# The mask under the local attention scores: copied into the score banks by ScalarE, not multiplied in by TensorE

**Profile.** The page is one execution under the profiler, slowest core; times in us unless marked ns, Lnnn a source line. Parts: engine busy times, 40 slices in busy tenths (PEclk is TensorE's granted clock), DMA queues, the critical chain, the costliest instruction groups (busy, mean ns, idle before and its releaser), DMA issues. The chain is left out here.

```text
span 2013.4 us, 81419 instructions
## 1 busy us (share of the span) xinstructions
PE 1873.9 (93%) x31919; PEld 1279.2 (64%) x32022; DVE 1400.1 (70%) x3018; ACT 1456.3 (72%) x2920; POOL 1525.5 (76%) x795
## 2 busy tenths in 40 slices
PE   7898657899999998999998999999999989999997
PEld 4666424566666665666665666666666656666665
DVE  3578545677777776777776777776777767777764
ACT  4567648877777776777776777777777767877763
POOL 2379769787888887788887888877888868888850
PEclk8889669999999999999999999999999999999998
DMA  3600001010112101021110121011120100111010
GB/s 97 171 1 1 1 21 42 21 43 24 31 34 77 42 21 44 24 74 42 26 41 22 43 66 53 22 30 38 28 89 24 43 23 24 53 32 43 24 43 22
DMA packets 50259, 80.39 MB, mean 40 GB/s; under 512 B 13211, under 2 KB 35533, under 8 KB 49101
## 3 DMA queue, kind: packets, MB, share of 16 engines
q1 hardware_dynamic: 49181, 73.95, 13.2%
q10 hardware_dynamic: 528, 1.05, 0.2%
q0 software_dynamic: 160, 0.00, 0.0%
HBM read 23.48 MB, written 3.57 MB: 13 GB/s over the span
## 5 line engine op out<-in xcount | busy, mean ns | idle before, releaser
L1225 POOL TENSOR_TENSOR rot<-raw,tab 128x1024 f32<-128x1024 f32 x192 | 453.3, 2361 | 289.7 <-DVE raw L1306 286.4
L1631 PE MATMUL ps_l<-wqkv,xT 128*128 (+1 forms) x1152 | 595.9, 620 | 21.1 <-issue 12.1
L1227 POOL TENSOR_TENSOR raw<-raw,tab 128x1024 f32<-128x1024 f32 x192 | 453.1, 2360 | 15.1
L1277 DVE TENSOR_REDUCE ps_l<-sq 128x8 f32<-128x512 f32 x384 | 258.1, 689 | 179.6 <-ACT sq L1474 179.3
L1474 ACT ACTIVATE sq<-ps_l 128x512 f32<-128x512 f32 x384 | 228.3, 595 | 121.2 <-PE ps_l L1631 120.1
L1631 PEld LDWEIGHTS ps_l<-wqkv,xT 128*128 128x128 f32 x1152 | 188.1, 193 | 132.9 <-issue 61.7
L1639 PEld LDWEIGHTS ps_l<-ident,rot 128*128 128x128 f32 x1536 | 178.7, 142 | 115.7 <-issue 93.1
L1639 PE MATMUL ps_l<-ident,rot 128*128 128x128 f32 x1536 | 229.8, 278 | 21.7 <-ACT raw L1480 10.0
L1306 DVE TENSOR_TENSOR raw<-raw,ps_l 128x1024 f32<-128x1024 f32 x192 | 229.1, 1214 | 10.5 <-issue 8.9
L1480 ACT ACTIVATE raw<-ps_l 128x512 f32<-128x512 f32 x384 | 229.1, 597 | 6.5 <-POOL rot L1233 6.5
L1232 POOL TENSOR_TENSOR rot<-rot,raw 128x1024 f32<-128x1024 f32 x96 | 226.4, 2359 | 7.5
(11 more groups left out here) (227 smaller groups left out, 3440.9 us busy)
## 6 DMA issues: line engine op xcount, KB each, us to landing
vs<-v_l SPq DMA_DIRECT2D x48, 390.0 KB, 4.0
vs<-v_l SPq DMA_DIRECT2D x120, 130.0 KB, 3.4
vs<-v_l SPq DMA_DIRECT2D x48, 260.0 KB, 4.1
wqkv<-in_wqkv SPq DMA_DIRECT2D x6, 1536.0 KB, 6.8
lwo<-in_lwo SPq DMA_DIRECT2D x48, 64.0 KB, 2.4
vw_flat<-vw_rows SPq DMA_DIRECT2D x4, 616.0 KB
vw<-vw_flat SPq DMA_DIRECT2D x4, 576.0 KB, 4.3
lw<-in_w SPq DMA_DIRECT2D x6, 341.0 KB
```

The lines of the kernel that those rows point to most:

```text
L1225: pool.tensor_tensor(w, r, tab[:, u, 2 * k, t:t + 1, :].broadcast_to([P, HEADS, DH]), ALU.mult).then_inc(rot_step, 1)
L1227: pool.tensor_tensor(r, r, tab[:, u, 2 * k + 1, t:t + 1, :].broadcast_to([P, HEADS, DH]), ALU.mult).then_inc(rot_step, 1)
L1277: dve.tensor_reduce(n2[:, t, 8 * j:8 * j + 8], sq[:, i % NSQ, :].rearrange("p (h d) -> p h d", d=DH), X_AXIS, ALU.add).then_inc(n2_done, 1)
L1631: pe.matmul(ring("project", t, j), xT[:, b, c0:c0 + P], w, start=True, stop=True).then_inc(proj_made if j < 4 else values_projected[t], 1)
```

**Old kernel.**

| What | before |
|---|---|
| median time | 2013.15 us (3 runs, 2012.2 to 2014.13) |
| the profiled execution: its time, its span | 2015.22 us, 2013.4 us |
| PE busy | 1873.9 us, 93% |
| PEld busy | 1279.2 us, 64% |
| POOL busy | 1525.5 us, 76% |
| ACT busy | 1456.3 us, 72% |
| DVE busy | 1400.1 us, 70% |

**Task.**

```python
def local_attention(q, k, v):            # after l2norm, gains and rotary tables
    ...
    mask = (it < jb) | (it > jb + w) | (jb == -1)
    sim = jnp.einsum('bhwie,bhwje->bhwij', bq, bk2) * QK_SCALE
    sim = jnp.where(mask, -jnp.finfo(sim.dtype).max, sim)
    attn = jax.nn.softmax(sim, -1)
    out = jnp.einsum('bhwij,bhwje->bhwie', attn, bv2)
...
# one layer: x = attn_layer(x) + x; x = ffn_layer(x) + x  (LayerNorm, gated GELU)
```

**Patch.** ACT gets a new piece, `mask_scores(s)`, that copies the mask table (bf16) into the score bank of step s. It waits until the step before last has been shifted out of that bank. `score` waits for both copies of its pair, and its products accumulate on them. Before the loop PE opens the two score banks once with a product each. The lists of PE, ACT and DVE are in a new order, and the ring's with them; between them the same pieces run as before, save for the masks.

```diff
@@ scalar @@
+            def mask_scores(l, b, u, s):
+
+                q = STEPS * half(l, b, u) + s
+                if isinstance(q, int) and q < 2:
+                    act.wait_ge(scores_open, 1)
+                later(act, shifted, q - 1)
+                act.activation(ps[:, PB_S + s % 2, :], wmask[:, u, :, :].rearrange("p w j -> p (w j)"), ACT.Copy).then_inc(masked, 1)
+
@@ tensor, score @@
                 if part == 0:
-                    if isinstance(h, int) and h == 0 and g2 == 0:
-                        pe.wait_ge(set_done, SET)
                     if g2 == 0:
                         pe.wait_ge(qk_out, 8 * h + 8)
                         if u == 1:
                             pe.wait_ge(k_before, B * l + b + 1)
-                    later(pe, shifted, q)
-                    for par in range(2):
-                        pe.matmul(ps[:, PB_S + par, :], ident_bf[:, :], wmask[:, u, :, :].rearrange("p w j -> p (w j)"), start=True, stop=False,
-                                  skip_group_check=True)
+                    pe.wait_ge(masked, q + 2)
+                    pe.sem_inc(score_begins, 1)
@@ tensor, ahead of the loop @@
+            pe.wait_ge(set_done, SET)
+            for par in range(2):
+                last = pe.matmul(ps[:, PB_S + par, :], ident_bf[:, :], wmask[:, 0, :, :].rearrange("p w j -> p (w j)"), start=True, stop=True)
+            last.then_inc(scores_open, 1)
             all_halves(pe, 5, work)
```

More of the change, by code:

```diff
@@ L968, in local_layers @@
         BANKS = 3
[L971 to L978, removed]
+        RING = [("project", 1, 5), ("project", 0, 0), ("xn",), ("qk", 0, 0), ("p", 3), ("gates_0_1",),
+                ("project", 0, 4), ("gate_2_value_0",), ("project", 0, 5), ("values_1_2",), ("qk", 0, 1),
+                ("project", 0, 1), ("project", 0, 2), ("project", 0, 3), ("qk", 0, 2), ("second_layer",), ("o", 2),
[3 rows of a table added]
+        BEHIND = [2, 0, 4, 1, 3, 4, 2, 4, 2, 4, 1, 0, 0, 0, 1, 4, 3, 2, 0, 1, 1, 0, 3, 2, 1, 0, 0, 3, 2, 1, 1, 1, 3,
+                  2, 2]
         def ring(*product):
@@ L1034, in local_layers @@
         v_moved = [sem("v_moved_first"), sem("v_moved_second")]
-        scores, mx_done, shifted, expd, rden_done = (
-            sem(n) for n in ("scores", "mx_done", "shifted", "expd", "rden_done"))
+        masked, scores, mx_done, shifted, expd, rden_done = (
+            sem(n) for n in ("masked", "scores", "mx_done", "shifted", "expd", "rden_done"))
         p_turned, p_out, pv_made, o_out, o_turned, oT_out = (
@@ L1043, in local_layers @@
             sem(n) for n in ("gates_made", "gate_2_made", "values_made", "gated", "hid_ready", "y_made"))
-        gate_begins, weigh_begins, aggr_begins, affine_begins = (
-            sem(n) for n in ("gate_begins", "weigh_begins", "aggr_begins", "affine_begins"))
-        f_turned, f_done, stored = sem("f_turned"), sem("f_done"), sem("stored")
+        gate_begins, score_begins, weigh_begins, aggr_begins, affine_begins = (
+            sem(n) for n in ("gate_begins", "score_begins", "weigh_begins", "aggr_begins", "affine_begins"))
+        scores_open, f_turned, f_done, stored = sem("scores_open"), sem("f_turned"), sem("f_done"), sem("stored")
         OUT = ((0, 8, 0), (8, 6, 2), (14, 2, 0))
@@ L1425, in work @@
                 run = at_half(halves)
+                run(4, take_o, 3)
+                run(1, inverse_norms, 0)
                 run(1, scale, 0, 0)
                 run(1, scale, 0, 1)
-                run(2, take_v, 0, 5)
-                run(3, take_o, 1)
-                run(4, statistics)
                 run(1, norms, 1, 0)
-                run(3, take_o, 2)
-                run(4, normalise)
+                run(3, shift, 2)
                 run(1, norms, 1, 1)
+                run(3, shift, 3)
                 run(1, norms, 1, 2)
                 run(1, norms, 1, 3)
+                run(3, take_o, 0)
                 run(1, norms_ready, 1)
+                run(4, add_attention)
+                run(3, take_o, 1)
+                run(1, inverse_norms, 1)
+                run(4, statistics)
+                run(1, scale, 1, 0)
+                run(4, normalise)
                 run(2, shift, 0)
+                run(1, scale, 1, 1)
                 run(2, shift, 1)
-                run(1, inverse_norms, 1)
-                run(3, take_o, 3)
+                run(2, take_v, 0, 4)
+                run(3, take_o, 2)
                 run(4, hidden, 0)
-                run(1, scale, 1, 0)
+                run(2, take_v, 0, 5)
                 run(4, hidden, 1)
@@ L1447, in work @@
                 run(0, norms, 0, 1)
-                run(1, scale, 1, 1)
                 run(0, norms, 0, 2)
-                run(3, add_attention)
-                run(2, shift, 2)
                 run(0, norms, 0, 3)
                 run(0, norms_ready, 0)
[L1454 to L1457, removed]
                 run(4, add_ffn)
@@ L1568, in work @@
                 run(3, exps, 0)
+                run(2, take_qk, 0, 1)
+                run(1, square, 0, 1)
+                run(1, take_raw, 0, 1)
                 run(1, square, 0, 2)
                 run(1, take_raw, 0, 2)
-                run(2, take_qk, 0, 0)
-                run(3, take_p, 0)
-                run(3, exps, 1)
                 run(1, square, 0, 3)
                 run(1, take_raw, 0, 3)
-                run(2, take_v, 1, 4)
+                run(2, take_qk, 0, 2)
+                run(3, exps, 1)
@@ L1577, in work @@
+                run(4, take_oT, 2)
                 run(1, norm_roots, 0)
[L1578 to L1589, removed]
+                run(3, take_p, 0)
@@ L1590, in work @@
                 run(1, square, 1, 0)
                 run(1, take_raw, 1, 0)
+                run(2, take_qk, 0, 3)
+                run(2, take_qk, 1, 0)
+                run(1, square, 1, 1)
+                run(1, take_raw, 1, 1)
+                run(4, take_oT, 3)
+                run(3, take_p, 1)
+                run(2, take_qk, 1, 1)
+                run(3, exps, 2)
+                run(1, square, 1, 2)
+                run(1, square, 1, 3)
+                run(2, mask_scores, 0)
+                run(3, exps, 3)
@@ L1592, in work @@
+                run(1, take_raw, 1, 2)
+                run(1, take_raw, 1, 3)
+                run(1, norm_roots, 1)
+                run(3, take_oT, 0)
+                run(2, mask_scores, 1)
+                run(2, take_qk, 1, 2)
                 run(2, take_qk, 1, 3)
+                run(2, take_v, 1, 4)
                 run(3, take_oT, 1)
                 run(4, variance_root)
-                run(1, square, 1, 1)
-                run(1, take_raw, 1, 1)
-                run(1, square, 1, 2)
@@ L1598, in work @@
-                run(1, take_raw, 1, 2)
+                run(3, take_p, 2)
+                run(0, use_gelu)
+                run(2, take_v, 1, 5)
+                run(0, square, 0, 0)
+                run(0, take_raw, 0, 0)
                 run(4, take_normalised)
-                run(1, square, 1, 3)
-                run(1, take_raw, 1, 3)
+                run(1, take_qk, 0, 0)
                 run(3, take_p, 3)
-                run(3, take_oT, 2)
-                run(1, norm_roots, 1)
-                run(1, use_gelu)
+                run(2, mask_scores, 2)
@@ L1606, in work @@
                 run(4, gates, 0)
                 run(4, gates, 1)
+                run(2, mask_scores, 3)
                 run(4, gates, 2)
[L1609 to L1613, removed]
                 run(4, use_exp)
@@ L1797, in work @@
                 run = at_half(halves)
-                run(1, project, 1, 2)
-                run(2, score, 0, 0)
+                run(2, project, 1, 5)
+                run(2, score, 0, 1)
+                run(0, project, 0, 0)
                 run(4, turn_xn)
-                run(1, project, 1, 3)
-                run(2, score, 0, 1)
+                run(1, turn_qk, 0, 0)
+                run(3, weigh, 2)
                 run(3, turn_p, 3)
+                run(4, gates_0_1)
+                run(2, project, 0, 4)
@@ L1804, in work @@
+                run(4, gate_2_value_0)
+                run(2, project, 0, 5)
+                run(4, values_1_2)
+                run(1, turn_qk, 0, 1)
+                run(0, project, 0, 1)
+                run(0, project, 0, 2)
+                run(0, project, 0, 3)
+                run(1, turn_qk, 0, 2)
+                run(3, weigh, 3)
+                run(4, second_layer)
                 run(3, turn_o, 2)
-                run(4, gates_0_1)
-                run(3, weigh, 3)
-                run(4, gate_2_value_0)
@@ L1808, in work @@
-                run(0, project, 0, 0)
                 run(2, score, 1, 0)
-                run(4, values_1_2)
-                run(0, project, 0, 1)
-                run(3, turn_o, 3)
-                run(2, score, 1, 1)
-                run(0, project, 0, 2)
-                run(1, turn_qk, 0, 0)
+                run(2, turn_p, 0)
```

(26 more changed lines are left out.)

**Forecast.** TensorE was taken to bound the local layers: 2013 us less 48 for the mask products plus 8 for waits gives 1973 us, with 1955 to 2006 in 8 of 10 cases.

**Outcome.** The kernel now needs 1.0% less time.

The changed kernel took 1989.1 us (median of 4 runs, 1983.86 to 1991.54) where the kernel before took 2012.68 us on the same chip: ratio 0.9895, 95% interval 0.9878 to 0.9911. Measured a second time beside other kernels, it gave 0.9872 (0.9841 to 0.9904). It is faster by 1.1 to 1.3%, 24 us in the first measurement; 40 were forecast.

The account below looks back on a forecast made before the run.

Parts of the forecast that it names:

- That TensorE bounds: Local layers, 1000 to 1800 us: TensorE sets the pace, busy 386 and 392 of every 400 us.
- That the products are worth 48 us: Local layers: taking 96 pairs of mask products, about 0.5 us each, off TensorE saves 48 us.
- The lines that I read: TensorE's projections from 1017.12 us: a successor could begin near 1017.94, scores begin at 1018.50, so a pair took about 0.5 us.
- That waits would give back 8 us: TensorE waiting for ScalarE's mask copies: waits the new orders leave take back 8 of the 48 us.
- The way to the slower side: Two late ScalarE copies between shift and score: TensorE waits 0.8 us per pair, +29, 2042 us; slower in all 0.15.
- the new lists must hide the copies: Scores wait for copies that start only after the bank's last scores are shifted; the new orders must hide this.
- I took a half to be 35.3 us: Local layers, 600 to 1800 us: 34 table loads, one per half, give 35.3 us per half; there are 48.

**Why the prediction was right in direction and range, and too large in size.**

The forecast was 1973 us, from 2013 less 48 for the mask products plus 8 for waits, with 1955 to 2006 as range. Measured were 1989.1 us, 24 less than before instead of 40.

**Main cause of the measured outcome.** TensorE sets the pace in the local layers, and the change takes four mask products per half from it. With the new lists held fixed, the kernel took 2013.05 us (ratio 1.0010 to before) with the products on TensorE and 1989.1 us (0.9895) with the copies on ScalarE. The new lists without the copies moved nothing. The copies in the old lists made the kernel slower, 2052.53 us (1.0220): the gain takes both, the swap and the reordering.

**That TensorE bounds: right.** It stayed busy 386 and 392 of 400 us after the change, as before, and the half became shorter, 34.03 us at the commonest before and 32.8 to 33.3 in most halves after.

**That the products are worth 48 us: the step that failed.** It was worked out as 96 pairs of 0.5 us, all of them gained in full. With the lists held and the mask left out altogether, the local layers lost 32.8 us: 32.4 in the 43 intervals between the last table loads of successive halves, 0.4 in fill and drain. Two things are in that:
- A pair is 0.43 us, shown in 80 places: 0.63 us from the transpose before it to the first score with it, 0.20 without. I had measured up to the start of the scores, which comes later than the product's successor would, whatever stands ahead of them. The lines that I read gave 1018.50 less 1017.94, 0.56 us, which I rounded down to 0.5. The same trace had the answer: 1.38 us from two projections to scores with a pair between them, 0.96 without. That takes 96 pairs to 41 us.
- While the pipeline fills and drains, PE isn't what all wait for, and a shorter PE list gained 0.4 us there, where five halves of two pairs would be 4.3. In the 43 intervals it gained 32.4 where 43 times 0.86 us would be 37.0. The quickest halves fell in full, from 33.7 to 32.8 us, but others stay at 33.3 and more, with copies and without a mask alike, so the copies aren't their cause. They stand at about the same halves of every layer. Some of their gaps, up to 1.0 us ahead of scores, are marked "issue", time in which the engine waits for nothing that the profile shows. What it is stays open.

**That waits would give back 8 us: near in size, but not by the waits forecast, so its nearness is luck.** By the spans, copies against no mask at all cost 12.3 us in the first trace of the change and 8.2 in the second, and 0.2 to 0.4% by the ratios (0.9895 and 0.9872 against 0.9851, intervals that overlap, so the size is only roughly known). Little of it lies in ordinary halves: the 39 of the 43 intervals that hold no layer boundary take 1.3 and 1.5 us more together, with medians of 33.25 and 33.26 us. The copies aren't wholly free even there: once per layer PE waits for ScalarE to copy q out, 4.1 us in four waits against 0.5 in two without a mask,

```profile
PE ps_l L1639 <- ACT qT L1514: 0.5, 2, 0.4
```

but the other ordinary halves make up for most of that. The fill is 4.2 to 4.3 us longer, and the four intervals with a layer boundary take 170.8 and 168.9 us together instead of 165.2. ACT in the fill of after:

```profile
315.54 0.60 ACT L1522 ACTIVATE ps_l<-wmask 128x512 f32<-128x512 bf16 x1
...
320.48 0.58 ACT L1522 ACTIVATE ps_l<-wmask 128x512 f32<-128x512 bf16 x1
...
330.28 1.13 ACT L1522 ACTIVATE ps_l<-wmask 128x512 f32<-128x512 bf16 x2
331.43 1.28 ACT L1527 ACT_TABLE_LOAD   x1
332.73 0.63 ACT L1527 ACTIVATE pr_l<-pr_l 128x512 f32<-128x512 f32 x1
```

The second copy of the first pair comes only after the roots of the norms with their two table loads, and the copies of the second pair run ahead of the first exponential. Each of the four puts ACT's next instruction about 0.5 us further behind the same instruction of the kernel without a mask, 2 us in all; the first exponential is 3.5 us behind. My reading is that ACT has no older half's pauses to hide the copies in; that wasn't tested. The rest isn't shown to be theirs: TensorE's clock is a rival. Over the fill the granted clock, the third number from the end, was 0.82 in after and 0.85 without a mask:

```profile
260.00:403.70 143.70, 99.03 (x1364) 56.10 (x1365) 73.44 (x145) 111.21 (x190) 110.01 (x54) 0.82 0.08 23
260.10:399.50 139.40, 95.37 (x1362) 54.99 (x1363) 73.48 (x145) 105.30 (x178) 110.04 (x54) 0.85 0.09 23
```

In the first trace of the change it was also lower at two of the four layer boundaries, 0.91 instead of 0.96 over 40 us each. Whether the lower clock lengthened these stretches or came of their pauses isn't separated.

The first exponential comes 72.7 us after the rotary tables begin; with the same lists and no mask it is 69.3, with the mask products on PE 68.4, and 61.3 before.

**What the forecast left out.** I costed the removed and the added instructions and took the new lists as neutral. In sum they are, by two effects that nearly cancel: with the mask products kept on TensorE they took 13.0 us less in the 43 intervals, 10.0 more in fill and drain. Neither effect was forecast, and that the sum comes to nothing is luck. Most of the late first exponential, 7.1 of 11.4 us, is theirs.

**The way to the slower side** was that copies come late to TensorE, by 0.8 us at each of 96 pairs, 2042 us. It didn't happen in the change, where PE's waits from 600 to 1800 us were, in order:

```profile
PE ps_l L1643 <- issue: 15.4, 4, 4.2
PE ps_l L1671 <- issue: 6.6, 9, 1.0
PE ps_l L1643 <- ACT qT L1514: 4.1, 4, 1.2
```

There is none for a copy. The first line is four waits at the layer boundaries, which the kernel before has too:

```profile
PE ps_l L1631 <- issue: 12.1, 4, 4.0
```

But the way is real: the same copies in the lists of before gave 2052.53 us, with 0.82 us of waiting for a copy in each half, at one of its two pairs, and the rest in short pauses elsewhere and in a longer fill. Moving two of them ahead of the table load gave 2052.7 us with 32.1 us of waiting for the gates instead. So the reordering, worth nothing alone, carries the swap: in the old lists ScalarE was idle 8 of 34 us per half on the average, and had none of it between the norms' roots and the gates. The forecast said that the new lists must hide the copies; in the filled pipeline they all but did. Which part of the reordering is needed for it wasn't tested.

One figure was read wrongly, without weight in the sum: I took a half to be 35.3 us, from 34 loads counted in 1200 us. The first and last starts of the 48 loads, 396.5 and 2003.4 us, give 34.2.

**What to carry to other kernels.**

Price an instruction in the pipelined stream by the distance between its neighbours in two traces, with it and without, not by its duration nor by the start of what follows. Multiply only by the rounds in which its engine really bounds: this pipeline of five stages over 48 halves had some five that gained next to nothing, and the new order of the lists lengthened fill and drain by nearly as much as it saved in between. Room on the receiving engine is local: look at the gaps where the moved piece must stand, between the release of its input and the need for its output, not at the average.

**What the runs showed of the hardware that was not expected.**

ScalarE's copy of 128x512 from SBUF in bf16 into a PSUM bank took 0.61 us (mean of 140), as long as its copies out of PSUM in f32 (0.60): with the direction and the width of the source both changed, no difference showed. And the score products accumulate on what ScalarE wrote, with each bank opened by a TensorE product only once, ahead of the loop. The Trainium skill, PSUM — Partial Sum Buffer, section The four PSUM rules, says that writes of ScalarE neither set nor clear the bits that decide between adding and overwriting, and that a product without the opening flag adds where a product had set them before. The one pair of opening products in the change fits this; no run here left it out together with the copies kept.
